# Third edge pass of a four-layer graph network: source rows masked by relation ahead of the product, sums of o and its square kept per slot on VectorE

### What is the reference?

```python
h = jnp.maximum(_layernorm(x, axis=-1), 0.0)
...
h = jnp.einsum('ni,rio->rno', x, W)                     # one product per relation
seg = edge_type * N + dst
counts = jax.ops.segment_sum(jnp.ones(edge_type.shape, dtype=x.dtype), seg, num_segments=N_REL * N).reshape(N_REL, N)
counts = jnp.maximum(counts, 1.0)
msgs = h[edge_type, src] / counts[edge_type, dst][:, None]
agg = jax.ops.segment_sum(msgs, dst, num_segments=N)
out = agg + x @ root + bias
mu = jnp.mean(out, axis=0)
var = jnp.var(out, axis=0)
```

### Which lines change?

Once, in `edge_tables`, the relation of every edge is turned into rows of zeros and ones (8 times 128 for each tile, bfloat16), which are stored in DRAM as `rel_mask`; the loop that built `rel_weight` is gone, and `own_weight` keeps one weight per edge. In the third pass a tile's mask row is loaded into all partitions. VectorE multiplies the transposed source rows, read from their bank, with the 8 masks into HM, and TensorE accumulates 8 products of HM with the relations' weights in one bank. ScalarE scales that by `own_weight` to MSG. The sums of `o` and its square over last slots are kept per slot on VectorE in `kept`, and two products with ones fold them after the last tile. Some steps have another lag.

```diff
@@ -458,6 +460,10 @@
 
             dve.wait_ge(turn_ready, 1)
             dve.tensor_copy(turned[:, :, :, :].rearrange("p a b c -> p (a b c)"), a_ps[0:H, :]).then_inc(rows_ready, 1)
+            dve.wait_ge(rows_ready, 1)
+            for r in range(R):
+                last = dve.tensor_scalar(rel_rows[:, :, r, :], turned[:, 1, :, :], float(r), None, ALU.is_equal)
+            last.then_inc(rel_made, 1)
 
             dve.wait_ge(nxt_done, 1)
             for o in range(2):
...
@@ -549,10 +555,7 @@
             dve.reciprocal(weight[:, 1, :], mine[:, :]).then_inc(w_ready, 1)
             dve.wait_ge(w_turned, 1)
             link(dve.tensor_copy(k.dinv[:, :], a_ps[:, 0:T]))
-            link(dve.tensor_copy(mine[:, :], a_ps[:, T:2 * T]))
-            for r in range(R):
-                link(dve.tensor_scalar(nxt[:, 0, :], typ[:, :], float(r), None, ALU.is_equal))
-                link(dve.tensor_tensor(k.rel_weight[:, :, r], nxt[:, 0, :], mine[:, :], ALU.mult))
+            link(dve.tensor_copy(k.own_weight[:, :], a_ps[:, T:2 * T]))
 
         @block.gpsimd
         def _(pool):
...
@@ -613,6 +616,10 @@
                 sp.dma_start(flat_dram[half * H:(half + 1) * H], turned[:, :, half, :]).then_inc(flat_out, 16)
             sp.wait_ge(flat_out, 32)
             sp.dma_start(flat[:, :, :], flat_rows).then_inc(flat_in, 16)
+            sp.wait_ge(rel_made, 1)
+            for half in range(2):
+                sp.dma_start(k.rel_mask[half * H:(half + 1) * H, :], rel_rows[:, half, :, :].rearrange("h r p -> h (r p)"))\
+                    .then_inc(rel_out, 16)
             sp.wait_ge(w_ready, 2)
             sp.wait_ge(flat_in, 16)
             sp.dma_start(flat_rows, weight[:, :, :]).then_inc(w_out, 16)
...
@@ -1435,20 +1443,22 @@
         L = LONG
         sb = lambda name, shape, count=L: [ctx.enter_context(nc.sbuf_tensor(f"e3_{name}{b}", shape, F32))
                                            for b in range(count)]
-        p = EdgePass(nc, ctx, "e3", k, 0, Norm.STEPS + "nm h hT ht rel pm ps pq msg y o osq st", "x_in x1_in",
+        p = EdgePass(nc, ctx, "e3", k, 0, Norm.STEPS + "nm h hT ht hm rel msg y o osq st", "x_in x1_in m_in",
                      "g_in o_out", L)
         w = p.w
         ln = Norm(nc, ctx, "e3", w, 2, p.turn["dve"], "h")
         XS, XD, H = sb("XS", [P, 2 * C]), sb("XD", [P, C]), sb("H", [P, 2, C])
-        HT = sb("HT", [C, 2, P])
-        PM, PS, PQ = sb("PM", [P, R, C], 2), sb("PS", [P, R // 2, C], 2), sb("PQ", [P, R // 4, C], 2)
+        HT = sb("HT", [C, P])
+        HM = sb("HM", [C, R, P], 2)
+        RM = [ctx.enter_context(nc.sbuf_tensor(f"e3_RM{b}", [C, R * P], BF16)) for b in range(L)]
         MSG, OX, OSQ = sb("MSG", [P, C]), sb("OX", [P, 2 * C]), sb("OSQ", [P, C])
         nm = sb("nm", [P, 2])
         bank = lambda name: ctx.enter_context(nc.psum_tensor(f"e3_{name}", [P, 512], F32))
-        krow, tot, hT, stat = (bank(n) for n in ("krow", "tot", "hT", "stat"))
+        krow, tot, stat, rel = (bank(n) for n in ("krow", "tot", "stat", "rel"))
         y = [bank(f"y{b}") for b in range(2)]
-        rel = [bank(f"rel{h}") for h in range(2)]
-        stats_taken = ctx.semaphore("e3_stats_taken")
+        hS, hD = bank("hS"), bank("hD")
+        kept = [ctx.enter_context(nc.sbuf_tensor(f"e3_kept{c}", [P, C], F32)) for c in range(2)]
+        stats_taken, cleared, folded = (ctx.semaphore("e3_" + n) for n in ("stats_taken", "cleared", "folded"))
         block = ctx.enter_context(nc.Block())
         s = Stages(L, T)
 
@@ -1461,6 +1471,8 @@
                     t, b, n = at
                     w.freed(sp, "h", n)
                     sp.dma_start(XD[b][:, :], tile_rows(k.slot_x2, t)).then_inc(w.moves["x_in"][b], 16)
+                    w.freed(sp, "hm", n)
+                    sp.dma_start(RM[b][:, :], k.rel_mask[t:t + 1, :].to_broadcast([C, R * P])).then_inc(w.moves["m_in"][b], 16)
                 if at := s.at(5, i, b0):
                     t, b, n = at
                     w.drained(sp, "o_out", b, n)
...
@@ -1481,15 +1493,18 @@
                     w.freed(pool, "h", n)
                     p.gather_linked(pool, XS[b][:, :], k.OX, t, b, "g_in")
 
-            s.each(pool, step, 9)
+            s.each(pool, step, 10)
             w.drain(pool, "o_out", T)
 
         @block.vector
         def _(dve):
             p.start(dve)
-
-            def step(i, b0):
-                if at := s.at(9, i, b0):
+            for c in range(2):
+                dve.memset(kept[c][:, :], 0.0).then_inc(cleared, 1)
+            dve.wait_ge(cleared, 2)
+
+            def step(i, b0):
+                if at := s.at(10, i, b0):
                     t, b, n = at
                     w.done(dve, "totsb", n)
                     w.done(dve, "y", n)
@@ -1497,38 +1512,31 @@
                     w.freed(dve, "st", n)
                     dve.tensor_tensor(OX[b][:, 0:C], y[b % 2][:, 0:C], p.totsb[b][:, :], ALU.add)\
                         .then_inc(w["o"], 1)
+                if at := s.at(12, i, b0):
+                    t, b, n = at
+                    w.done(dve, "osq", n)
+                    w.done(dve, "st", n - 1)
+                    for c, src in enumerate((OX[b][:, 0:C], OSQ[b][:, :])):
+                        last = dve.scalar_tensor_tensor(kept[c][:, :], src, k.is_last[:, t:t + 1], kept[c][:, :], ALU.mult,
+                                                        ALU.add)
+                    last.then_inc(w["st"], 1)
                 now, first = s.at(6, i, b0), s.at(2, i, b0)
                 if now:
                     t, b, n = now
                     p.masks(dve, [krow, krow], t, b, n)
-                    w.done(dve, "rel", n)
-                    w.freed(dve, "ps", n, 2)
-
-                    for h in range(2):
-                        last = dve.tensor_tensor(
-                            PM[b % 2][:, h * 4:h * 4 + 4, :], rel[h][:, :].rearrange("p (r c) -> p r c", c=C),
-                            k.rel_weight[:, t, h * 4:h * 4 + 4].rearrange("p (r c) -> p r c", c=1).to_broadcast([P, 4, C]), ALU.mult)
-                    last.then_inc(w["pm"], 1)
+                    w.done(dve, "hT", n)
+                    w.landed(dve, "m_in", b, n)
+                    w.freed(dve, "rel", n, 2)
+                    dve.tensor_tensor(HM[b % 2][:, :, :], hS[:, 0:P].rearrange("c (r p) -> c r p", r=1).to_broadcast([C, R, P]),
+                                      RM[b][:, :].rearrange("c (r p) -> c r p", p=P), ALU.mult).then_inc(w["hm"], 1)
                 if first:
                     t, b, n = first
                     w.landed(dve, "g_in", b, n)
                     w.landed(dve, "x_in", b, n)
                     ln.stats(dve, (XS[b][:, C:2 * C], XD[b][:, :]), b, n)
-                if now:
-                    t, b, n = now
-                    w.done(dve, "pm", n)
-                    w.freed(dve, "pq", n, 2)
-                    dve.tensor_tensor(PS[b % 2][:, :, :], PM[b % 2][:, 0:4, :], PM[b % 2][:, 4:8, :], ALU.add)\
-                        .then_inc(w["ps"], 1)
                 if first:
                     t, b, n = first
                     ln.mean(dve, b, n)
-                if now:
-                    t, b, n = now
-                    w.done(dve, "ps", n)
-                    w.freed(dve, "msg", n, 2)
-                    dve.tensor_tensor(PQ[b % 2][:, :, :], PS[b % 2][:, 0:2, :], PS[b % 2][:, 2:4, :], ALU.add)\
-                        .then_inc(w["pq"], 1)
                 if first:
                     t, b, n = first
                     ln.shifted(dve, b, n)
@@ -1538,77 +1546,74 @@
                     w.freed(dve, "h", n)
                     dve.scalar_tensor_tensor(nm[b][:, :], ln.mv[b][:, :, 0], -1.0, ln.rs[b][:, :], ALU.mult, ALU.mult)\
                         .then_inc(w["nm"], 1)
-                if now:
-                    t, b, n = now
-                    w.done(dve, "pq", n)
-                    w.freed(dve, "tot", n)
-                    dve.tensor_tensor(MSG[b][:, :], PQ[b % 2][:, 0, :], PQ[b % 2][:, 1, :], ALU.add)\
-                        .then_inc(w["msg"], 1)
                 if first:
                     t, b, n = first
                     ln.inverse(dve, b, n)
 
-            s.each(dve, step, 9)
-            dve.wait_ge(w["st"], T + L)
+            s.each(dve, step, 12)
+            dve.wait_ge(folded, 1)
             dve.tensor_copy(k.stats_edges[:, :], stat[:, 0:2]).then_inc(stats_taken, 1)
             dve.wait_ge(stats_taken, 1)
 
         @block.tensor
         def _(pe):
             pe.wait_ge(p.zeroed, 1)
-            pe.matmul(stat[:, 0:2], k.zero_row[:, :], k.zero_row[:, 0:2], start=True, stop=True, skip_group_check=True)
-
-            def step(i, b0):
-                if at := s.at(11, i, b0):
-                    t, b, n = at
-                    w.done(pe, "osq", n)
-                    for c, src in enumerate((OX[b][:, 0:C], OSQ[b][:, :])):
```

(52 more changed lines are left out.)

### What did one profiled run look like?

The page is one execution under the profiler, slowest core; times in us unless marked ns, Lnnn a source line. Parts: engine busy times, 40 slices in busy tenths (PEclk is TensorE's granted clock), DMA queues, the critical chain, the costliest instruction groups (busy, mean ns, idle before and its releaser), DMA issues. The chain is left out here.

```text
span 6085.6 us, 105588 instructions
## 1 busy us (share of the span) xinstructions
PE 4481.8 (74%) x22422; PEld 3198.6 (53%) x22422; DVE 4250.0 (70%) x18480; ACT 2478.5 (41%) x6573; POOL 4002.6 (66%) x4813
## 2 busy tenths in 40 slices
PE   7776665499989998998999957777777777666610
PEld 2232222377766666665666645555566666555510
DVE  8877776666655554778999967777555555599920
ACT  0122221377754443333444458888322222244410
POOL 0577777566665554555666637676788888777767
PEclk9999998699975555999999978888888888755555
DMA  0000000366642222663333335555222222122222
GB/s 7 2 1 1 1 1 7 103 220 217 221 129 80 81 80 80 193 193 99 93 94 94 94 113 173 173 173 173 89 67 66 67 66 66 54 77 77 77 80 81
DMA packets 727032, 572.40 MB, mean 94 GB/s; under 512 B 99616, under 2 KB 630804, under 8 KB 726501
## 3 DMA queue, kind: packets, MB, share of 16 engines
q1 hardware_dynamic: 626148, 387.56, 21.0%
q0 software_dynamic: 100352, 179.07, 10.7%
HBM read 284.76 MB, written 295.91 MB: 95 GB/s over the span
## 5 line engine op out<-in xcount | busy, mean ns | idle before, releaser
L1122 ACT COPY e_totsb<-e_tot 128x128 f32<-128x128 f32 x980 | 255.9, 261 | 645.0 <-PE e_tot L1116 630.5
L364 ACT COPY so_base<-so_run 128x392 f32<-128x392 f32 x392 | 190.2, 485 | 803.8 <-PE so_run L322 634.4
L1099 PE MATMUL e_krow<-ident,key 128*128 128x128 f32 x1960 | 493.1, 344 | 28.7 <-DVE e_totsb L1078 28.7
L1116 PE MATMUL e_tot<-e_totsb,e_carry 128*128 128x128 f32 x1960 | 497.8, 347 | 0.0
L318 PE MATMUL so_pick<-so_base,so_lo_t 128*128 128x392 f32 x784 | 381.2, 571 | 133.2 <-DVE so_got L265 129.1
L1082 POOL DMA_INDIRECT e_XX<-out,index x392 | 385.0, 982 | 129.4 <-issue 78.5
L392 POOL DMA_INDIRECT pairs_dram<-so_numbers,so_place x392 | 385.9, 984 | 109.1 <-POOL so_place L388 109.1
L1582 PE MATMUL e_rel<-w_rel,e_HT 128*128 128x512 f32 x784 | 385.1, 614 | 65.0 <-DVE e_PM L1508 65.0
L1099 PEld LDWEIGHTS e_krow<-ident,key 128*128 128x128 f32 x1960 | 410.0, 259 | 29.6 <-DVE e_totsb L1078 29.6
L1116 PEld LDWEIGHTS e_tot<-e_totsb,e_carry 128*128 128x128 f32 x1960 | 412.9, 261 | 0.0
L1107 DVE TENSOR_SCALAR e_carry<-e_krow,key,last 128x128 f32<-128x128 f32 x980 | 394.9, 403 | 0.0
(11 more groups left out here) (421 smaller groups left out, 15030.6 us busy)
## 6 DMA issues: line engine op xcount, KB each, us to landing
ox_dram<-e_XO SPq DMA_DIRECT2D x196, 128.0 KB
n_X<-in_x SPq DMA_DIRECT2D x97, 256.0 KB
h_dram<-n_H SPq DMA_DIRECT2D x97, 256.0 KB
ox_dram<-n_X SPq DMA_DIRECT2D x97, 256.0 KB, 2.6
g_dram<-n_G SPq DMA_DIRECT2D x97, 256.0 KB, 2.7
ox_dram<-n_O SPq DMA_DIRECT2D x97, 256.0 KB, 3.1
n_O<-ox_dram SPq DMA_DIRECT2D x97, 256.0 KB
n_X<-ox_dram SPq DMA_DIRECT2D x97, 256.0 KB
```

The lines of the kernel that those rows point to most:

```text
L1099: pe.matmul(banks[b % 2][:, 0:P], self.k.key[:, self.o, t + 1:t + 2].to_broadcast([P, P]), self.k.ident[:, :], start=True, stop=True).then ...
L1116: pe.matmul(banks[b % 2][:, 0:C], self.carry[b][:, :], self.totsb[(b - 1) % self.L][:, :], start=False, stop=True).then_inc(self.w["tot"], 1)
L1122: act.copy(self.totsb[b][:, :], banks[b % 2][:, 0:C]).then_inc(self.w["totsb"], 1)
```

### How fast was the old version?

| | before |
|---|---|
| median of three runs | 6086.34 us |
| profiled execution | 6087.41 us |
| span in the profile | 6085.6 us |
| PE busy over the span | 4481.8 us (74%) |
| PEld busy | 3198.6 us (53%) |
| DVE busy | 4250.0 us (70%) |
| ACT busy | 2478.5 us (41%) |
| POOL busy | 4002.6 us (66%) |
| first and last start of the relation products (e_rel) | 2771.1 and 3522.5 us |

### What happened to the run time?

Run time went up by 7.5%.

The kernel takes 6544.33 us (median, 6541.07 to 6550.65) against 6086.59 us before: the ratio is 1.0753, with a 95% interval of 1.0735 to 1.0772. The prediction, 6330 us in a range of 6270 to 6530, had the direction but not the size.

What follows compares the result with a forecast made beforehand. The prediction took a ring of waits between VectorE and TensorE in the third pass as the bound: its steps sum to 5.2 us a tile, about 5.1 with overlapping ends, +250 us over 196 tiles, giving 6330 us, range 6270 to 6530.

Steps and rivals of the forecast that it cites:

- that ring: Third edge pass: VectorE and TensorE wait for each other in turn, about 5.1 us a tile, +250 us over 196 tiles.
- The parts of the ring: Third pass, per tile: masks 0.57 us, product 1.28, handover 0.3, transposes 0.22, sums and y 0.66, products 1.76, key spreading 0.39.
- TensorE keeps its full clock in the likeliest case: Third edge pass: the 6330 us forecast added no time for a lower TensorE clock.
- a slower case: Third edge pass: TensorE idles nearly 2 us a tile, and a lower granted clock would add 100 to 200 us more.
- VectorE alone would need 3.2 us a tile: Third edge pass: VectorE's own work after removing folds and adding two sums, about 3.2 us a tile.
- without the ring the kernel would take 5960 us: Third pass: if the ring overlaps, VectorE's 3.2 us a tile sets it, kernel about 5960 us; chance of faster 0.08.
- The shorter table code returns a few us: End of edge_tables: its shorter table code was to return a few us.
- the mask loads are off the ring: Third edge pass: loading the masks was to stand outside the ring that sets a tile's time.

### Why was the prediction wrong?

The main cause of the 458 us is the order in which two engines now wait for each other. A tile's masks wait for TensorE's key spreading; the masked product stands behind the masks on VectorE; the next transposes wait for that product, because its bank is single; and on TensorE the next key spreading stands behind those transposes, the sums, y and all eight products. No tile overlaps that ring. With nothing but the masked product moved ahead of the masks, the kernel took 6094.57 instead of 6544.33 us. Of the pass's loss, 239 us are this ring at TensorE's full clock, and 215 us are the clock, which fell because the ring leaves TensorE idle in every tile.

The prediction reached its number in these steps:

- *The new order is a ring of about 5.1 us a tile, +250 us in all.* Right. A tile at full clock took 5.08 us in the changed kernel's timeline, against 3.83 before, and when seven products without use, issued in TensorE's idle time, kept its clock at full level, the kernel took 6325.02 us, 238 us above the time before. The forecast of 6330 us was the time of this case. The parts of the ring held as well, but for the masked product with its handover: 1.36 us, for 1.28 + 0.3.
- *TensorE keeps its full clock in the likeliest case; a lower one would add 100 to 200 us.* This is the step that failed: the sum held nothing for the clock. The granted clock in the pass was 0.81; of 195 tiles 62 took 5.07 or 5.08 us and 130 about 6.70, 1.63 us more, and this cost 215 us: 1204.9 us from the first to the last product of the pass, against 990.0 us with the idle time filled. It is the ring's idle time that costs the clock: TensorE idled 2.0 us in every tile, and with that time filled the granted clock was 1.00. The Trainium skill's page "Perfetto Trace Analysis", section "Matmul Optimizations", says that the matmul engine scales its power with its utilization, so that products should run back to back in batches. The trace agrees in the clock: the same products at 0.81 with 2.0 us idle a tile ran at 1.00 once the gap was filled. TensorE's busy share alone would not have told: it was 68% of the pass at 0.81, 72% at 0.77 with the two products of the sums back on TensorE, and 80% at 1.00 with the masked product first. The prediction had the hint, a later pass of the kernel before in which TensorE was busy 76% at a clock of 0.83, but kept it as a slower case. Even that case was too small: 250 us of ring and its upper 200 us of clock come to 6536 us.
- *The clock's price stands apart from the ring's.* The prediction named one price for the slower case, whatever the ring; the runs show that they are linked. With the two products of the sums back on TensorE, fast and slow tiles alike grew by 0.44 or 0.45 us, about 87 us in all; but the slow tiles rose from 130 to 167 of 195, and the kernel lost 169 us.
- *VectorE alone would need 3.2 us a tile, and without the ring the kernel would take 5960 us.* Wrong as well. With the masked product first on VectorE and the root first on ScalarE, which takes the ring and a smaller one behind it away, the tile took 3.75 us, VectorE was busy for 687 of 738 us of the pass, and the kernel took 6069.49 us, 17 us under the time before. The estimate took 0.67 and 0.6 us of folds off VectorE, added 0.6 us for the sums over last slots, and left everything else as long as it was. The folds gave back 1.10 us by their starts and the sums took 0.52. But the folds had stood between steps of the layer norm and had covered their latency; without them these steps took 1.31 instead of 0.77 us. The Trainium skill's page "Perfetto Trace Analysis", section "Optimizing Scalar/DVE Operations", says that each operation has a fixed overhead of data access, and that the profiled latency shows about twice what it holds the engine for, since the half for the write's acknowledgement overlaps with the next instruction. The trace agrees where that next one is independent: before, nm of 0.15 us was followed 0.07 us after its start. Where it is not, the trace shows a wait: with the folds gone the aggregates started 0.17 us after the end of the statistics that they read.
- *The shorter table code returns a few us, the mask loads are off the ring.* Right: VectorE's last step of the table code starts at 1110.51 instead of 1117.67 us, and of these 7 us 2.5 are left at the first product (2768.6 against 2771.1 us). With all 196 mask loads in place the reordered kernel is within 8 us of the time before.

### What carries over to other kernels?

When a step moves to another engine, write down for every single-buffered tile who waits for whom, add the program order of each engine, and look for a ring; its length, not the busiest engine, is then the time of a tile, and one line of order can be worth more than the work moved. A ring that leaves TensorE idle in every tile can have a second price, its clock, here almost as large as the first (215 and 239 us): price the ring at both levels before a range is given. And an instruction that is removed from between dependent small ones can give back less than its duration, since it had covered their latency: here the layer norm's steps grew by 0.54 us a tile when 1.10 us of folds went from between them.

### What was not expected of the hardware?

Idle times of 2.0 us, once in each tile of 5.07 to 6.82 us, were enough for TensorE's granted clock to go up and down within the pass: 0.81 on average, with the same eight products in 1.95 us in one tile and 3.28 in the one before. With the masked product first, TensorE idled 0.79 us ahead of the transposes of a tile of 3.88 us, and the clock stayed at 1.00. So an addition of useless work, 7 products in each tile in place of most of the idle time, made the kernel 219 us faster than the change without them. Why some tiles ran at the full level and their neighbours did not, at the same idle time, stays open.
